# A recommendation tower on one core: three blocks of products laid out by DMAs, the dense part of a layer computed apart, the last block's upper layers in two halves

## The chip, the cores and the metric

The kernel runs on one core of a Trainium2 chip. The metric is the device time of one execution in microseconds (us), of which the median of several executions is taken. All engines of the core work at once: TensorE (PE in the profile, PEld its weight loads), VectorE (DVE), ScalarE (ACT), GpSimd (POOL), and SyncE (SP), which here only issues DMAs. They wait for each other by semaphores.

## The reference

All arithmetic is float32. The batch is 512 samples. `e` holds 26 embedding rows of 64 numbers for each sample, gathered from 26 tables.

```python
x = layer_norm(r_dense_t @ Wd.T, gd, bd)                  # 512 x 128, from 256 dense features
y = layer_norm(einsum('bnd,ed->bne', e, Ws), gs, bs)      # 26 rows of 128
y = einsum('bne,pn->bep', y, Wsi)                         # 26 rows mixed to 32
y = swapaxes(layer_norm(y, gsi, bsi), 1, 2)
T = concatenate([x[:, None, :], y], axis=1)               # 33 rows of 128 for each sample
Z = einsum('bnd,bmd->bnm', T, T)                          # products of all pairs of rows
out = layer_norm(Z[:, TRIL_I, TRIL_J] @ Wl.T, gl, bl)     # 528 products -> 512, the first 384 used
h = concatenate([out[:, :384], r_dense_t], axis=1)        # 640
h = maximum(h @ W_top1 + b_top1, 0)                       # 512
h = maximum(h @ W_top2 + b_top2, 0)                       # 256
y = h @ W_top3                                            # 1
```

## The kernel before

The batch is cut into 16 pieces of 32 samples (`PS`), and four pieces make a block of 128 samples (`NBLK` = 4 blocks). Every engine runs one loop, `for i in range(LOOPS)`, with a fixed order written out by hand, and the stages of a piece are spread over three turns of it. A turn of TensorE's loop is called loop i here; it begins with `weigh(i)`.

**The lower layers, piece by piece.** GpSimd gathers the rows of a piece (6 or 7 indirect DMAs of 128 rows each, 104 in all) and waits for nobody once the indices are there. TensorE transposes them (`turn`, L256), multiplies by a Gram matrix (`weigh`, L266), and VectorE gets the variance of each row from it (`row_variance`, L655 and L662) and scales the rows in place (`rows_scaled`, L669). TensorE mixes the rows (`mix`, L281, into `pU`) and embeds them (`embed`, L291, into `pY`). ScalarE squares the result (L514), VectorE adds the squares (`variance`, L676), ScalarE takes the root (L518), VectorE scales into `T` (`scaled`, L680 and L682), and TensorE forms the products of all pairs of rows of each sample (`interact`, L307, into `pZ`). ScalarE (`low_columns`, L525) and VectorE (`fold`, L690) copy the products of a piece into `zf`, four samples above each other on the partitions. In loop i, TensorE does `weigh(i)`, `embed(i - 1)`, upper work, `mix(i)`, `turn(i + 1)`, upper work, `interact(i - 1)`; VectorE does `row_variance(i)`, `fold(i - 2)`, `rows_scaled(i)`, `variance(i - 1)`, `scaled(i - 1)`, then upper work.

**The upper layers, block by block.** Block k starts in loop `first_upper(k)` = 4(k + 1) + 1, that is 5, 9, 13 and 17; the last lies behind all pieces. In four loops it does:

- `relay`: 24 matmuls with slices of the identity move the products of a block from `zf` to a layout with the products on the partitions and the 128 samples along the row (L318 for two single columns, L323 for the rest, into `pM`); VectorE copies the latter to `zr` (`relaid`, L698), ScalarE the former to `z9` (L530). Behind `turn`, the first half of `linear` (L335, L336: the layer of 528 to 512, as 20 matmuls of 128x128x128 in all)
- the second half of `linear`; ScalarE squares (L534); `squares_summed`, four matmuls with ones that add the squares over the partitions (L345); root (L540), and on VectorE, behind `scaled`, reciprocal and scaling (`upper_norm`, L703 and L705)
- `first_layer`, 20 matmuls of 128x128x128: 12 on the normalized 384 rows, 8 on the 256 dense features (L353); bias and ReLU in four ScalarE instructions (L545)
- `second_layer`, 8 matmuls (L361), ReLU (L551), `answer` (L368), copy to `ysb` (L556)

A float32 matmul of the program appears as two MATMUL records, each with a weight load. All upper matmuls of a block share one PSUM bank, `pM`. During the first loops the engines also prepare weights: among them `weight_sums`/`weight_rows` (L580, L740) in loop 2, `shift_rows` (L397), `single_rows`, and `offsets_folded` (L412: 12 matmuls with one moving column) in loop 4.

## Time and profile before

| | us |
|---|---|
| median of 3 runs | 204.03 (201.57 to 204.3) |
| the profiled execution's own time | 201.76 |
| its span, first to last instruction | 200.0 |

The profile comes from the profiled execution, so every duration below is to be compared with 200.0 and 201.76; the 1.76 us between the two lie outside the span.

### The profile page before, as it was taken

The page shows a single profiled execution, that of the slowest core. Times are in us where ns is not written, and L with a number is a line of the kernel's source. Part 1 is how long each engine was busy: PE and PEld are TensorE (multiplying, and loading weights), DVE is VectorE, ACT ScalarE, POOL GpSimd, SP SyncE. Part 2 cuts the span into 40 slices and gives each one's busy share as a digit, 9 for nine tenths or more (in the row PEclk, how much of TensorE's full clock was granted, in tenths as well). Part 3 has the DMA queues.
Part 4 walks back from the last instruction along what each step waited for, and adds up shares of the span by engine and source line. Part 5 has one row for each costly group of instructions (what it writes and reads, how often), then busy time and mean ns, then how long its engine had stood idle before and what let it go on. Part 6 is the DMA issues. An engine that isn't in the chain of part 4 may idle for free.

```text
span 200.0 us, 5323 instructions
## 1 busy us (share of the span) xinstructions
PE 158.7 (79%) x2297; PEld 124.0 (62%) x2297; DVE 110.4 (55%) x222; ACT 81.3 (41%) x173; POOL 99.3 (50%) x108
## 2 busy tenths in 40 slices
PE   0690596695499799979988997998899798588574
PEld 0270454443178578959766984977698595378573
DVE  3259706785988472866458286837647681610300
ACT  2021243538253743644663444366444537201021
POOL 3778777777777777777777777750000000000000
PEclk9997559999679589999999999999999999979789
DMA  5517128411111111111111111110000000000000
...
DMA packets 5946, 8.02 MB, mean 40 GB/s; under 512 B 2178, under 2 KB 3330, under 8 KB 5795
## 3 DMA queue, kind: packets, MB, share of 16 engines
...
HBM read 7.67 MB, written 0.00 MB: 38 GB/s over the span
## 4 chain that ended last, share of the span: by engine, by line
PE 57%; DVE 25%; ACT 11%; issue 5%; DMA 2%; SPq 1%
PE pM L353 10%; PE pM L335 8%; PE pV L266 7%; DVE T L682 6%; PE pZ L307 5%; PE pU L281 5%; PE pY L291 5%; PE pM L323 4%; DVE tvar L676 4%; ACT t L514 3%; DVE rvar L662 2%; PE pR L256 2%; DVE prod L655 2%; PE pY L422 2%; PE pM L336 2%
## 5 line engine op out<-in xcount | busy, mean ns | idle before, releaser
L238 POOL DMA_INDIRECT rows<-in_tables,idx x104 | 99.1, 953 | 34.3 <-issue 31.4
L655 DVE TENSOR_TENSOR prod<-pV,rows 128x192 f32<-128x192 f32 (+1 forms) x32 | 10.5, 369 | 32.3 <-PE pV L266 32.3
L281 PE MATMUL pU<-wexp,rows 128*64 128x192 f32 (+4 forms) x256 | 22.2, 320 | 5.4 <-DVE rows L669 5.4
L281 PEld LDWEIGHTS pU<-wexp,rows 128*64 128x64 f32 x256 | 18.8, 147 | 11.3 <-DVE rows L669 5.9
L266 PE MATMUL pV<-gram,rowsT 64*128 64x64 f32 x208 | 17.7, 301 | 5.7 <-ACT rowsT L491 5.7
L676 DVE TENSOR_REDUCE tvar<-t 128x32 f32<-128x1024 f32 x16 | 19.5, 1220 | 3.6 <-ACT t L514 2.5
L307 PE MATMUL pZ<-T 128*32 128x34 f32 x1024 | 13.8, 203 | 9.0 <-DVE T L682 4.5
L266 PEld LDWEIGHTS pV<-gram,rowsT 64*128 64x128 f32 x208 | 15.4, 208 | 8.3 <-issue 7.7
L507 ACT COPY pY<-bias 128x1024 f32<-128x1024 f32 x16 | 16.3, 1019 | 10.3 <-DVE bias L780 7.2
L291 PE MATMUL pY<-uT,wsg 64*128 64x512 f32 x64 | 19.4, 655 | 1.0 <-ACT pY L507 1.0
L682 DVE TENSOR_TENSOR T<-pY,trs 128x1024 f32<-128x1024 f32 x16 | 19.6, 1224 | 0.6
L307 PEld LDWEIGHTS pZ<-T 128*32 128x32 f32 x1024 | 11.6, 113 | 12.9 <-issue 7.4
L335 PE MATMUL pM<-zr,wg 128*128 128x128 f32 x128 | 17.3, 278 | 0.8 <-DVE zr L698 0.8
L335 PEld LDWEIGHTS pM<-zr,wg 128*128 128x128 f32 x128 | 15.5, 192 | 3.6 <-issue 2.3
L496 ACT ACTIVATE rsd<-rvar,eps 128x7 f32<-128x7 f32 (+1 forms) x16 | 4.8, 300 | 31.5 <-DVE rvar L662 31.5
L514 ACT ACTIVATE t<-pY 128x1024 f32<-128x1024 f32 x16 | 16.1, 1009 | 1.4 <-PE pY L291 1.4
L353 PE MATMUL pM<-zn,w_sb 128*128 128x128 f32 x96 | 14.6, 292 | 2.0 <-DVE zn L705 2.0
L353 PEld LDWEIGHTS pM<-zn,w_sb 128*128 128x128 f32 x96 | 12.9, 203 | 4.5 <-issue 2.3
L502 ACT COPY uT<-pU 128x512 f32<-128x512 f32 x16 | 9.3, 583 | 9.6 <-PE pU L281 9.5
L518 ACT ACTIVATE tsd<-tvar,eps 128x32 f32<-128x32 f32 x16 | 5.1, 322 | 16.3 <-DVE tvar L676 16.3
L353 PE MATMUL pM<-dense_sb,w_sb 128*128 128x128 f32 x64 | 10.6, 293 | 0.0
L256 PE MATMUL pR<-const,rows 128*128 128x128 f32 (+1 forms) x56 | 10.5, 308 | 0.0
(104 smaller groups left out, 209.5 us busy)
## 6 DMA issues: line engine op xcount, KB each, us to landing
rows<-in_tables,idx POOLq DMA_INDIRECT x104, 2.5
...
```

Source lines behind the costliest of these rows:

```text
L238: pool.indirect_dma_start(out=rows[:, g, :], out_offset=None, in_=tables, in_offset=bass.IndirectOffsetOnAxis(ap=idx[:, g:g + 1], axis=0), ...
L256: got = nc.tensor.transpose(pR[0:D * w, P * j:P * (j + 1)], rows[:, c:c + w, :], ident)
L266: got = mm(pV[:, 512 * h + D * j:512 * h + D * (j + 1)], rowsT[D * h:D * (h + 1), i % 2, P * j:P * (j + 1)], gram[D * h:D * (h + 1), :], s ...
L281: got = mm(pU[D * h:D * (h + 1), PJ * a:PJ * (a + w)], rows[:, chunk(i, c), :], wexp[:, c, k:k + w, :], start=n == 0, stop=n == len(both[0 ...
L291: got = mm(pY[:, 512 * h:512 * (h + 1)], wsg[D * h:D * (h + 1), :], uT[D * h:D * (h + 1), :], start=False, stop=True, skip_group_check=True)
L307: got = mm(pZ[PJ * s:PJ * (s + 1), NCOL * g:NCOL * (g + 1)], T[:, t, SC:], T[:, t, :], start=True, stop=True)
L335: mm(pM[:, P * m:P * (m + 1)], wg[:, c, P * m:P * (m + 1)], zr[:, c, :], start=c == 0, stop=False)
L353: got = mm(pM[:, P * m:P * (m + 1)], w1_sb[:, c, P * m:P * (m + 1)], rhs, start=c == 0, stop=c == NK - 1)
L507: a.copy(pY[:].rearrange("p (h n) -> p h n", h=2), bias[:].unsqueeze(1).to_broadcast([P, 2, SB * PJ])).then_inc(y_bias, 1)
L514: a.activation(t2[:].rearrange("p s q -> p (s q)"), pY[:], ACT.Square).then_inc(t_sq, 1)
L676: v.tensor_reduce(out=tvar[:], in_=t2[:], op=ALU.add, axis=AX.X).then_inc(t_var, 1)
L682: v.tensor_tensor(T[:, PS * i:PS * (i + 1), SC:], pY[:].rearrange("p (s q) -> p s q", q=PJ), trs[:].unsqueeze(2).to_broadcast([P, PS, PJ]) ...
```

## The change

- **Relay by DMA.** For the blocks 0, 1 and 2 the 24 matmuls, `relaid` and the copy of the single columns are gone. SyncE waits for the last `fold` of the block and issues 24 DMAs from `zf` to `z9` (8, of 32 partitions x 32 numbers) and to `zr` (16, of 32 partitions x 128 numbers). `linear` waits until all 24 have landed (`relayed[b]`). `zf` has the sample group as its innermost index now, so that the rows read by a DMA are contiguous.
- **Batches.** The upper layers go by `BATCHES` = (first piece, pieces): three of four pieces as before, and the last block as two of two pieces (64 samples), batches 3 and 4, which still use matmuls for the relay. With p the last piece of a batch, both halves of `linear` stand in loop p + 3, `squares_summed` and `first_layer` in loop p + 4, `second_layer` and `answer` in loop p + 5. Batch 4 and the rest of batch 3 stand behind the loops.
- **Squares.** VectorE adds the four groups of squares (`squares_added`, a reduction of 128x512 to 128x128), and one matmul with ones adds over the partitions. `squares_added` and `upper_norm` stand in the middle of VectorE's loop p + 4, ahead of `variance`.
- **Dense part.** `dense_layer(k)` multiplies the 256 dense features by their rows of `w1` for the four blocks in the loops 2 and 5; ScalarE keeps the result with the bias in `hd` (`dense_kept`). `first_layer` has 12 matmuls; VectorE adds `hd` (`dense_added`), and one ScalarE instruction is the ReLU.
- **Setup.** `w1` is loaded right behind the first loads; the offsets are folded in loop 1, the weights of `linear` are prepared in loop 3 rather than 2; the dense features' moments on VectorE and `dense_turned` stand in loop 0 behind the first rows. `T` is a ring of two blocks.

The core of the diff. Left out are the setup moves, `relay`, and functions that differ only in bank, width or buffer; unmarked lines are common to both:

```diff
-NK = 5
+NU, ND = USED // P, DENSE // P
+BATCHES = [(0, 4), (4, 4), (8, 4), (12, 2), (14, 2)]
+NRELAY = 3
...
+        T = sb("T", [P, 2 * P, NCOL])
+        zf = sb("zf", [P, 2, FC, BG])
...
+        zr = sb("zr", [P, 2, QC * P])
...
+        LOOPS = NPIECE + 2
+        LAST = len(BATCHES) - 1
+        def loop_of(b, stage):
+            p = sum(BATCHES[b]) - 1
+            if b < NRELAY:
+                return p + {"relay": 2, "linear": 3, "sums": 4, "first": 4, "second": 5, "answer": 5}[stage]
+            if b < LAST:
+                return p + {"relay": 2, "linear": 3, "sums": 3, "first": 4, "second": 4, "answer": 4}[stage]
+            return p + 2
+        def width(b):
+            return PS * BATCHES[b][1]
+        def of_batch(b, row):
+            k, g = BATCHES[b][0] // PPB, NG * (BATCHES[b][0] % PPB)
+            return row[:, P * k:P * (k + 1)].rearrange("p (s g) -> p s g", s=4)[:, :, g:g + NG * BATCHES[b][1]]
+        def bank(b):
+            return pM if b < NRELAY else pR if b < LAST else pU
...
+            for b in range(NRELAY):
+                sp.wait_ge(z_fold, sum(BATCHES[b]))
+                if b >= 2:
+                    sp.wait_ge(l_done, 2 * (b - 1))
+                for s in range(4):
+                    for q in range(2):
+                        sp.dma_start(z9[PJ * q:PJ * (q + 1), P * b + BG * s:P * b + BG * (s + 1)],
+                                     zf[PJ * s:PJ * (s + 1), b % 2, q, :]).then_inc(relayed[b], 16)
+                    for q in range(4):
+                        sp.dma_start(zr[PJ * q:PJ * (q + 1), b % 2, P * s:P * (s + 1)],
+                                     zf[PJ * s:PJ * (s + 1), b % 2, SC + QC * q:SC + QC * (q + 1), :]
+                                     ).then_inc(relayed[b], 16)
+            sp.wait_ge(o_sb, len(BATCHES))
...
+            def linear(b, part):
                 if part == 0:
-                    pe.wait_ge(m_sb, k + 1)
-                    pe.wait_ge(n_sb, k + 1)
+                    if b < NRELAY:
+                        pe.wait_ge(relayed[b], 16 * 24)
+                        if b >= 1:
+                            pe.wait_ge(o_sb, b)
+                    else:
+                        pe.wait_ge(m_sb, b - NRELAY + 1)
+                        pe.wait_ge(n_sb, b - NRELAY + 1)
+                w = width(b)
+                z = zr[:, b % 2, 0:QC * w].rearrange("p (s c g) -> p c s g", s=4, c=QC)
                 for m in range(2 * part, 2 * part + 2):
+                    to = bank(b)[:, w * m:w * (m + 1)]
                     for c in range(QC):
-                        mm(pM[:, P * m:P * (m + 1)], wg[:, c, P * m:P * (m + 1)], zr[:, c, :], start=c == 0, stop=False)
-                    got = mm(pM[:, P * m:P * (m + 1)], w9c[:, P * m:P * (m + 1)], z9[:, samples(k)],
-                             start=False, stop=True)
+                        mm(to, wg[:, c, P * m:P * (m + 1)], z[:, c], start=c == 0, stop=False)
+                    got = mm(to, w9c[:, P * m:P * (m + 1)], of_batch(b, z9), start=False, stop=True)
...
+            def squares_summed(b):
+                pe.wait_ge(l_sum, b + 1)
+                w = width(b)
+                mm(bank(b)[:, 3 * w:4 * w], ones[:], uss[:, b % 2, 0:w], start=True, stop=True).then_inc(q_done, 1)
+            def first_layer(b):
+                pe.wait_ge(l_sb, b + 1)
+                w = width(b)
                 for m in range(H1 // P):
-                    for c in range(NK):
-                        rhs = zn[:, c, :] if c < USED // P else dense_sb[:, c - USED // P, samples(k)]
-                        got = mm(pM[:, P * m:P * (m + 1)], w1_sb[:, c, P * m:P * (m + 1)], rhs,
-                                 start=c == 0, stop=c == NK - 1)
+                    for c in range(NU):
+                        got = mm(bank(b)[:, w * m:w * (m + 1)], w1_sb[:, c, P * m:P * (m + 1)],
+                                 zn[:, b % 2, w * c:w * (c + 1)], start=c == 0, stop=c == NU - 1)
...
+                for b in range(len(BATCHES)):
+                    if i == loop_of(b, "second") and b < NRELAY:
+                        if b == 0:
                             pe.wait_ge(ld_w2, 16)
+                        if i == NPIECE:
+                            interact(i - 2)
+                        second_layer(b)
+                    if i == loop_of(b, "linear") and b < LAST:
+                        if b == 0:
+                            pe.wait_ge(hd_sb, NBLK)
+                            pe.wait_ge(wg_ready, QC)
+                        linear(b, 0)
+                    if i == loop_of(b, "sums") and b < NRELAY:
+                        squares_summed(b)
+                    if i == loop_of(b, "relay") and NRELAY <= b < LAST:
+                        relay(b)
                 if i < NPIECE:
                     if i == 0:
                         pe.wait_ge(wexp_ready, 1)
                     mix(i)
                 if i + 1 < NPIECE:
                     turn(i + 1)
+                if i == 0:
+                    dense_turned()
+                if i == 1:
+                    offsets_folded()
+                if i == 2:
+                    dense_layer(1)
+                if i == 5:
+                    dense_layer(3)
+                for b in range(len(BATCHES)):
+                    if i == loop_of(b, "first") and b < NRELAY:
+                        if b == 0:
+                            pe.wait_ge(w1_ready, 1)
+                        first_layer(b)
+                    if i == loop_of(b, "answer") and b < NRELAY:
+                        answer(b)
+                    if i == loop_of(b, "linear") and b < LAST:
+                        linear(b, 1)
+                if 0 <= i - 1 < NPIECE and i != NPIECE - 1:
+                    if (i - 1) % PPB == 0:
+                        pe.wait_ge(xcol_sb, (i - 1) // PPB + 1)
                     interact(i - 1)
+            squares_summed(LAST - 1)
+            relay(LAST)
+            first_layer(LAST - 1)
+            linear(LAST, 0)
+            linear(LAST, 1)
+            second_layer(LAST - 1)
+            squares_summed(LAST)
+            answer(LAST - 1)
+            first_layer(LAST)
+            second_layer(LAST)
+            answer(LAST)
...
+                    act.wait_ge(relayed[k - 2], 16 * 24)
+                a.copy(zf[:, k % 2, :, g:g + NG],
+                       pZ[:, 0:SIDE].rearrange("p (g n) -> p n g", n=NCOL)[:, 0:FC, :]).then_inc(z_low, 1)
...
+            def squares_added(b):
+                dve.wait_ge(l_sq, b + 1)
+                w = width(b)
+                v.tensor_reduce(out=uss[:, b % 2, 0:w], in_=usq[:, b % 2, 0:4 * w].rearrange("p (m n) -> p n m", n=w),
+                                op=ALU.add, axis=AX.X).then_inc(l_sum, 1)
+
+            def upper_norm(b):
+                dve.wait_ge(l_std, b + 1)
+                w = width(b)
+                v.reciprocal(urs[:, b % 2, 0:w], usd[:, b % 2, 0:w]).then_inc(l_inv, 1)
+                dve.wait_ge(l_inv, b + 1)
+                v.tensor_tensor(zn[:, b % 2, 0:NU * w].rearrange("p (m n) -> p m n", n=w),
+                                bank(b)[:, 0:NU * w].rearrange("p (m n) -> p m n", n=w),
+                                urs[:, b % 2, 0:w].unsqueeze(1).to_broadcast([P, NU, w]), ALU.mult).then_inc(l_sb, 1)
+
+            def dense_added(b):
+                dve.wait_ge(h1_done, b + 1)
+                k, g, n = BATCHES[b][0] // PPB, NG * (BATCHES[b][0] % PPB), NG * BATCHES[b][1]
+                v.tensor_tensor(h1[:, b % 2, 0:4 * width(b)].rearrange("p (m s g) -> p m s g", s=4, g=n),
+                                bank(b)[:, 0:4 * width(b)].rearrange("p (m s g) -> p m s g", s=4, g=n),
+                                hd[:, :, samples(k)].rearrange("p m (s g) -> p m s g", s=4)[:, :, :, g:g + n],
+                                ALU.add).then_inc(h1_add, 1)
...
+            for i in range(LOOPS):
                 if i < NPIECE:
                     row_variance(i)
+                if 0 <= i - 2 < NPIECE and i != NPIECE:
                     fold(i - 2)
+                if i == 0:
+                    dense_moments()
+                for b in range(NRELAY):
+                    if i == loop_of(b, "sums"):
+                        squares_added(b)
                 if i < NPIECE:
                     rows_scaled(i)
+                if i == 0:
+                    dense()
+                if i == 1:
+                    offsets_folded()
+                for b in range(NRELAY):
+                    if i == loop_of(b, "sums"):
+                        upper_norm(b)
                 if 0 <= i - 1 < NPIECE:
                     variance(i - 1)
+                if i == NPIECE:
+                    fold(i - 2)
+                for b in range(NRELAY, LAST):
+                    if i == loop_of(b, "relay"):
+                        relaid(b)
                 if 0 <= i - 1 < NPIECE:
                     scaled(i - 1)
+                if i == NPIECE:
+                    squares_added(LAST - 1)
+                for b in range(NRELAY):
+                    if i == loop_of(b, "first"):
+                        dense_added(b)
                 if i == 1:
                     columns()
+                if i == 3:
                     weight_rows()
                     shift_rows()
+                if i == 4:
                     single_rows()
```

The order on SyncE's queue. Before, behind the first loads (`hi_sb` and `wlx_sb` are the last two of them):

```order
L219 DMA hi_sb<-in_hi 128x16
L219 DMA wlx_sb<-in_wlx 32x512
L221 DMA wl_sb<-in_wl 128x2048
L225 DMA w_sb<-in_w 128x512 x5
L227 DMA w_sb<-in_w 128x4x256
L229 DMA out_y<-ysb 1x512
```

And now, up to the first of the eight groups that make the rest of the first batch's relay and both others:

```order
L243 DMA hi_sb<-in_hi 128x16
L243 DMA wlx_sb<-in_wlx 32x512
L246 DMA w_sb<-in_w 128x512 x5
L248 DMA wl_sb<-in_wl 128x2048
L250 DMA w_sb<-in_w 128x4x256
L258 DMA z<-zf 32x32 x2
L261 DMA zr<-zf 32x128 x4
```

The five loads of `w1` moved ahead of `wl`. The last two rows stand there four times for each of three batches: 24 DMAs in a row.

TensorE's rows at loop 14. Before, from the end of loop 13 (`linear`'s first half, `interact(12)`) through `weigh(14)` (L266) and `embed(13)` (L291) to `linear`'s second half:

```order
L335 MATMUL pM<-zr,wg 128x128 x4
L336 MATMUL pM<-z,w9c 128x128
L307 MATMUL pZ<-T 32x34 x32
L266 MATMUL pV<-gram,rowsT 128x64 x7
L291 MATMUL pY<-uT,wsg 128x512 x2
L335 MATMUL pM<-zr,wg 128x128 x4
L336 MATMUL pM<-z,w9c 128x128
```

Now, from `turn(14)` and `interact(12)` (L341) at the end of loop 13 through `weigh(14)` (L302), `embed(13)` (L327), the first half of `linear` (L383, L384) and the head of `mix(14)`:

```order
L292 MATMUL pR<-const,rows 64x128
L341 MATMUL pZ<-T 32x34 x32
L302 MATMUL pV<-gram,rowsT 128x64 x7
L327 MATMUL pY<-uT,wsg 128x512 x2
L383 MATMUL pM<-zr,wg 128x128 x4
L384 MATMUL pM<-z,w9c 128x128
L383 MATMUL pM<-zr,wg 128x128 x4
L384 MATMUL pM<-z,w9c 128x128
L317 MATMUL pU<-wexp,rows 64x160
```

`linear` of the third block now begins in loop 14, behind `embed(13)` and ahead of `mix(14)`, and its first matmul is the one that waits for the 24 DMAs.

TensorE's last rows. Before, all behind `interact(15)`, with the relay (L318, L323) and both layers at 128 columns; its last ones:

```order
L345 MATMUL pZ<-usq,ones 128x128 x4
L353 MATMUL pM<-zn,w_sb 128x128 x3
L353 MATMUL pM<-dense_sb,w_sb 128x128 x2
...
L361 MATMUL pM<-h,w_sb 128x128 x8
L368 MATMUL pM<-h,cols 1x128 x2
```

Now, from `interact(15)`; banks `pR` and `pU` hold the batches 3 and 4:

```order
L341 MATMUL pZ<-T 32x34 x32
L391 MATMUL pR<-uss,ones 128x64
L356 MATMUL pZ<-zf,const 32x16 x8
L362 MATMUL pU<-zf,const 32x64 x16
L398 MATMUL pR<-zn,w_sb 128x64 x12
L383 MATMUL pU<-zr,wg 128x64 x4
...
L407 MATMUL pR<-h,w_sb 128x64 x8
L391 MATMUL pU<-uss,ones 128x64
L415 MATMUL pR<-h,cols 1x64 x2
L398 MATMUL pU<-zn,w_sb 128x64 x12
L407 MATMUL pU<-h,w_sb 128x64 x8
L415 MATMUL pU<-h,cols 1x64 x2
```

Matmuls of batch 3 stand between those of batch 4, and each has 64 moving columns where it had 128.

VectorE's rows in loop 15 now (before, L703 and L705 stood behind `scaled`, and L345's squares needed no row here):

```order
L780 TENSOR_REDUCE rvar<-prod 128x6
L809 COPY_PREDICATED zf<-hi_sb,pZ 128x16x8
L821 TENSOR_REDUCE uss<-usq 128x128
L785 RECIPROCAL rrs<-rsd 128x6
L787 TENSOR_TENSOR rows<-rows,rrs 128x384
L827 RECIPROCAL urs<-usd 128x128
L829 TENSOR_TENSOR zn<-pM,urs 128x384
L794 TENSOR_REDUCE tvar<-t 128x32
```

Three instructions moved or came in ahead of `tvar`, the first link of the chain to `T`.

## Rows read from the trace of the kernel before

**Rows 1.** The page's part 2: busy tenths and TensorE's clock in 40 slices.

```profile
PE   0690596695499799979988997998899798588574
PEclk9997559999679589999999999999999999979789
```

**Rows 2.** Timeline, loop 12 and the head of 13: start us, us, engine, line, what.

```profile
132.15 1.10 PE L266 MATMUL pV<-gram,rowsT 64*128 64x64 f32 x14
...
139.19 0.77 PE L307 MATMUL pZ<-T 128*32 128x34 f32 x64 [0.54 <-DVE T L682]
...
139.88 0.89 PE L266 MATMUL pV<-gram,rowsT 64*128 64x64 f32 x12
...
141.94 0.30 DVE L690 COPY_PREDICATED zf<-hi_sb,pZ 128x128 f32<-128x128 int32 x1
```

**Rows 3.** Timeline, TensorE in the loops 13 to 15: relay, linear, mix, turn, weigh.

```profile
142.77 2.11 PE L323 MATMUL pM<-zf,const 128*32 128x128 f32 x30
...
151.46 1.16 PE L335 MATMUL pM<-zr,wg 128*128 128x128 f32 x8
...
153.88 1.25 PE L281 MATMUL pU<-wexp,rows 128*64 128x160 f32 x16
...
155.07 0.55 PE L256 MATMUL pR<-const,rows 128*128 128x128 f32 x3
...
158.67 0.89 PE L266 MATMUL pV<-gram,rowsT 64*128 64x64 f32 x12
```

**Rows 4.** Timeline of SyncE's queue: start us, us of the issue.

```profile
4.49 0.43 SPq L219 DMA_DIRECT2D wlx_sb<-in_wlx  x1
14.68 0.34 SPq L221 DMA_DIRECT2D wl_sb<-in_wl  x1
28.27 2.23 SPq L225 DMA_DIRECT2D w_sb<-in_w  x5
```

**Rows 5.** The page's part 6 and its like: DMAs, KB, us to landing.

```profile
ws_sb<-in_ws_t SPq DMA_DIRECT2D x1, 64.0 KB, 1.9
...
hi_sb<-in_hi SPq DMA_DIRECT2D x1, 8.0 KB, 4.6
```

**Rows 6.** Stretches of 2 us (PE, PEld, DVE, ACT, POOL busy; granted clock; DMA share, GB/s).

```profile
52.00:54.00 2.00, 0.34 (x2) 0.00 (x0) 1.79 (x6) 0.84 (x2) 1.67 (x2) 0.50 0.18 33
...
56.00:58.00 2.00, 1.99 (x34) 1.20 (x34) 1.92 (x3) 0.88 (x2) 1.41 (x2) 0.51 0.13 28
```

**Rows 7.** Groups by shape: busy us, mean ns; idle before, releaser.

```profile
L662 DVE TENSOR_REDUCE rvar<-prod 128x7 f32<-128x448 f32 x8 | 5.0, 620 | 0.3
L703 DVE RECIPROCAL urs<-usd 128x128 f32<-128x128 f32 x4 | 3.8, 952 | 11.2 <-ACT usd L540 11.2
L705 DVE TENSOR_TENSOR zn<-pM,urs 128x384 f32<-128x384 f32 x4 | 2.2, 557 | 0.1
```

**Rows 8.** Timeline, TensorE: matmuls with one moving column; a mix at half clock.

```profile
60.54 2.75 PEld L412 LDWEIGHTS pM<-cols,w_sb 128*128 128x128 f32 x24 [0.86 <-DVE w9c L756]
...
54.33 2.29 PE L281 MATMUL pU<-wexp,rows 128*64 128x96 f32 x16 [1.99 <-DVE rows L669]
```

**Rows 9.** Timeline, early: the first rows copied, the first block's last fold, `weigh(9)`.

```profile
19.65 0.56 ACT L491 COPY rowsT<-pR 128x512 f32<-128x512 f32 x1
...
70.19 0.30 DVE L690 COPY_PREDICATED zf<-hi_sb,pZ 128x128 f32<-128x128 int32 x1
...
104.01 0.89 PE L266 MATMUL pV<-gram,rowsT 64*128 64x64 f32 x12
```

**Rows 10.** Timeline of the last stretch: interact, first layer, second layer, last copy.

```profile
173.50 0.86 PE L307 MATMUL pZ<-T 128*32 128x34 f32 x64 [0.54 <-DVE T L682]
...
187.12 1.17 PE L353 MATMUL pM<-zn,w_sb 128*128 128x128 f32 x6 [2.04 <-DVE zn L705]
...
194.71 2.05 PE L361 MATMUL pM<-h,w_sb 128*128 128x128 f32 x16 [1.23 <-ACT h L545]
...
198.11 0.26 ACT L556 COPY ysb<-pM 1x128 f32<-1x128 f32 x1 [0.69 <-PE pM L368]
```

362 lines of the change are left out of this document (180 added, 182 removed).

## The prediction

> **What bounds the kernel now.** I read four views in this order. The page's slices come first: from about 70 us on TensorE is busy 8 to 10 tenths of every slice, except at the end, and its clock is full in the middle and low in three places: early, from 50 to 70 us, and at the end [rows 1]. Then the timeline of one light loop: from `weigh(12)` at 132.15 to `weigh(13)` at 139.88 it takes 7.7 us, and `interact` waits in it for VectorE's `T`, not for matmuls [rows 2]. So 7.7 us is what the chain over VectorE and ScalarE allows (0.3 less with six chunks in a piece instead of seven), and only TensorE's work beyond it costs time. Then the spacing of whole blocks: `weigh(9)` at 104.01 [rows 9], `weigh(13)` at 139.88 [rows 2], `weigh(15)` at 158.67 [rows 3]. A block takes 35.9 us where four light loops would take 30.2; so all that emptying TensorE can give in the steady part is some 5.5 us a block. The two loops 13 and 14, which hold the relay and `linear`, take 18.8 us together. Last, the tail: from `weigh(15)` to the end of the last copy (198.11 + 0.26) it is 39.7 us, and behind `interact(15)` everything is one chain in which engines take turns [rows 10].
>
> **The relay of three blocks by DMA.** It removes 24 matmuls of the program, 2.5 us of TensorE with the single columns [rows 3], and `relaid`. In their place stands a queue. SyncE issues one DMA after the other; behind an idle time one issue took 0.34 us, in a row 0.43, and the five loads of `w1` took 2.23 us, which is 0.33 + 4 x 0.43 and small gaps: 0.45 us a DMA [rows 4]. The length of an issue did not follow the size: 32 rows of 2 KB took 0.43 as well. The last of 24 is thus issued 23 x 0.45 = 10.4 us after the fold, and lands about 1.9 us later (64 KB into SBUF), or 4.6 in the worst case of the early queue [rows 5]. With 0.1 us for the wait, D = 12.4 us from `fold(p)` to `relayed`. Bounds: every issue at the idle 0.34 and a landing of 1.3 (less than any row, since these DMAs are smaller) give 9.5; 0.6 an issue and a late landing give 18. None of the rows shows a DMA from SBUF to SBUF; I take 12.4, since the row of `w1` is the nearest: equal DMAs in a row.
>
> How much of D is covered? `fold` ends 2.4 us into loop p + 2 (141.94 + 0.30 against 139.88) [rows 2]. TensorE reaches `linear` in loop p + 3, 1.95 us after that loop's start (in before, `linear` at 151.46 stands as far behind the weigh of its loop), so after 7.4 - 2.4 + 1.95 = 7.0 us. It then waits 12.4 - 7.0 = 5.4 us. Behind the waiting matmul stand `mix`, `turn`, the other half of `linear` and `interact`; ScalarE's `uT` waits for `mix`, and so the next loop's `embed` for both. Nothing takes TensorE's place. From the fold to the start of loop p + 4 the time is D + 2.2 (half of `linear`: 20 records at 0.11) + 1.2 (mix) + 0.6 (turn) + 2.2 + 0.7 (interact) = D + 6.9 = 19.3 [rows 3].
>
> First the row, then the rule: an issue on SyncE took 0.43 to 0.45 us here [rows 4]. The Trainium skill, "DMA: Bandwidth & Descriptors", section "Anatomy of one DMA — SWDGE (gpsimd) path", puts the sequencer's dispatch at about 50 ns within a fixed cost of about 2 us; it speaks of GpSimd's path. By it, estimated, 24 DMAs would be there 24 x 0.05 + 2 = 3.2 us after the fold, and the wait would be nothing; that is the rival "no wait" below.
>
> **The clock after the wait.** In before, TensorE idled from 47.9 to 50.8 and was little used up to 54.3; its granted clock was 0.50 (the lower level, 1.2 GHz) in 52 to 54 and still in 56 to 58, though it was busy all through the latter [rows 6], and a `mix` took 2.29 us [rows 8] where it takes 1.25 [rows 3]. A wait of 5.4 us is longer than that idle time. Three times a stretch at half clock should follow, some of it within the wait itself. I take 4 us of work at half speed, 2.0 us lost a block; bounds 0 and 3.3 (6.5 us at half clock, about the length of the low stretch from 51.5 to 58).
>
> **Loop p + 4.** `squares_added` reduces 512 columns; 448 take 0.62 [rows 7], so 0.65. It stands ahead of `rows_scaled`, and `urs` (0.95) and `zn` (0.56) now stand ahead of `variance` instead of behind `scaled`: the chain to `T` grows by 0.65 + 1.5, from 7.4 to 9.6 us. TensorE's 12 matmuls of `first_layer` (24 x 0.11 = 2.65) fit in it. The dense addition behind `scaled` hides beside `interact` and `weigh` (1.6 us). Three of four matmuls with ones fall away, hidden. Loop p + 5 stays at 7.7: the second layer fitted in loop 12 too.
>
> **Blocks.** After, from the fold: 12.4 + 6.9 + 2.0 + 9.6 + 7.7 = 38.6 to the start of loop p + 6, and 2.4 more from one block's loop to the next: 41.0. Before, the same stretches: from the fold at 70.19 + 0.30 to 104.01 [rows 9], 33.5; 35.9; and for loops 13 and 14, 18.8 against 2.4 + 12.4 + 6.9 + 2.0 = 23.7. The sums: +5.1, +5.1, +4.9.
>
> **The setup and the dense parts.** `rowsT` of the first piece waited to 19.65 [rows 9] for the dense moments, which now come later: the first `mix` is 3 to 4 us earlier. `offsets_folded` (24 records, 2.75 us [rows 8]) then stands ahead of `interact(0)` and VectorE waits for it ahead of `variance(0)`, which gives that back. The four dense layers add 4 x 16 x 0.11 = 7 us of TensorE in the loops 2 and 5, and 16 ScalarE instructions of about 0.3; the weight preparation stands a loop later, and half of the former half-clock stretch stays. In sum I put `fold(3)` 1.0 us later than before (bounds -4 and +4).
>
> **The last block in halves.** A matmul with half as many moving columns is not half as long. 24 weight loads of 128x128 with one moving column took 2.75 us, 0.115 us each [rows 8], against 0.11 to 0.12 with 128 columns (16 records in 2.05) [rows 10]. So `linear`, 40 records, stays at 4.4 us for 64 samples, and the block's matmuls are now paid twice. From the start of loop 15: `squares_summed(2)` waits for `squares_added` to 3.4; relay(3), 2.0 (32-column weights, so a little under the 2.5 of before); mix to 6.6; `T(14)` at 8.8, the bias, then `embed(15)` to 11.1. Now `interact(14)`, `second_layer(2)` (2.0), `linear(3)` (2 x 2.2) and `answer(2)` (0.6) stand ahead of `interact(15)`: 18.9 us, though `T(15)` is ready at 15.5; before it began at 14.8 (173.50 - 158.67). From there: `interact` 0.75, copies to `zf` 0.75, relay(4) 2.0, `first_layer(3)` 2.65 (covers `relaid`), `linear(4)` 4.4, `second_layer(3)` 2.0 (covers the squares), sum 0.25, root, reciprocal and scaling of 64 columns 1.4, first layer 2.65, addition and one ReLU 0.95, second layer 2.0, ReLU 0.65, answer and copy 0.75: 21.3, where before it was 24.9. The first layer alone gives 3.7 of the savings, since before it ran at half clock for a while (187.12 to 193.5). The tail is 18.9 + 21.3 = 40.2 + 0.1 for gaps, against 39.7: +0.6. It would be 7 less if matmuls of 64 columns took half.
>
> By the Trainium skill, "TensorE: Matmul & The Clock Gate", section "LDWEIGHTS (loading the stationary operand)", a load's time goes with its columns alone, 107 ns for 128: the rule speaks against this part of the change, and the row gives 0.115.
>
> **The sum.** 1.0 + 5.1 + 5.1 + 4.9 + 0.6 = 16.7. The profiled execution's span of 200.0 becomes 216.7, its time 201.76 becomes 218.5. That execution lies 1.1% below the median of 204.03; I forecast 218. About 2% either way is what a measurement of this kernel can tell from no change: above 208.1 is slower, below 200 faster.
>
> **The rivals.**
> - No wait: the queue is much quicker than its rows say, and D is under 7.0, the point from which this decides. Then the two loops take 7.4 + 8.95, each block saves 5.4 of the wait and 2.0 of the clock: 218.5 - 3 x 7.4 = 196.3, and on the median's scale 198.6, faster. For it: TensorE does lose 2.5 us of relay a block. Against: [rows 4]. Chance 0.12.
> - A shorter wait (D about 9.5, 2.5 us a block, no fall of the clock): 218.5 - 6.0 - 8.7 = 203.8, no change. 0.12.
> - The wait as computed, but the clock stays up: 212.5. 0.16.
> - Matmuls of 64 columns stream at half the time: 211.5. Against it stands the row with one column. 0.08.
> - DMAs out of SBUF take longer, 0.6 us an issue or late landings, D about 16: 218.5 + 11 = 229. 0.08.
> - The forecast: 0.44, with its own range 213 to 224.
>
> Left out at both ends are most of the first and a part of the longest: 201 to 228. Faster 0.12, same 0.13, slower 0.75.
>
> **What would show it.** On SyncE, 24 rows at a pitch of 0.45 us after each of three folds; three waits of TensorE of about 5 us ahead of `linear`, ended by a DMA; a granted clock of 0.5 behind each; loops 7, 11 of about 9.6 us; 0.11 us a record in the 64-column matmuls; `interact(15)` late behind `linear(3)`. A pitch under 0.25 us would make the whole forecast wrong, and so would a wait that is there but swallowed by another one later in the same loop.

## The result and the profile after

The changed kernel takes 243.05 us (median of 10, 241.19 to 249.91) against 202.89 us of the kernel before (median of 10 beside it, 201.35 to 207.0): a ratio of 1.196, 95% interval 1.189 to 1.202. The forecast was 218 us with a range of 201 to 228. The direction was right, the size was not, and the time lies outside the range. The profiled execution took 240.43 us, with a span of 238.6. Executions in which the chip ran every kernel slower are left out of the ratios, and where a time below is called undisturbed, they are left out of it too.

The page of the changed kernel answers to [rows 1] and shows where TensorE's share went: its slices, the chain (part 4), the group of `linear` (part 5: busy time, mean ns, idle time ahead and what ended it) and the DMAs of `zr` (us to landing).

```profile
PE   1975976999289706979854089797621979899885
PEclk9996595899859955979999559999955599999955
...
PE 47%; DVE 20%; SPq 18%; ACT 6%; issue 5%; DMA 4%
...
L383 PE MATMUL pM<-zr,wg 128*128 128x128 f32 x96 | 17.7, 345 | 28.8 <-DMA zr<-zf 28.8
...
zr<-zf SPq DMA_DIRECT2D x48, 16.0 KB, 1.8
```

Three holes stand in TensorE's line behind the setup (the 0 of slice 15, the 0 of slice 23, the 2 and 1 of slices 30 and 31), and each stands over two or three 5s in the clock line. SyncE, which held 1% of the chain before, holds 18% of it now. TensorE waited 28.8 us for `zr`, in three waits.

SyncE's own queue during the second relay, grouped by line: start, us, what.

```profile
121.03 1.14 SPq L258 DMA_DIRECT2D z<-zf  x2
122.21 2.50 SPq L261 DMA_DIRECT2D zr<-zf  x4
...
126.02 3.08 SPq L261 DMA_DIRECT2D zr<-zf  x4
...
134.22 2.49 SPq L261 DMA_DIRECT2D zr<-zf  x4
```

Four issues take 2.50 us: 0.62 each, where [rows 4] had 0.43 to 0.45 for loads from DRAM. (These prices are a group's length divided by its issues; a single row here is 0.59 us long, and the next begins 0.63 us after it.) One issue in this block took 1.2 us, and each of the other two blocks has one such late issue as well. The last ends at 136.71, and by the page (1.8 us to landing) its data are there at about 137.9, when `linear` begins. The same stretch on TensorE, from `linear` to the next loop's `weigh`, answers to [rows 3]:

```profile
137.94 2.08 PE L383 MATMUL pM<-zr,wg 128*128 128x128 f32 x8 [9.81 <-DMA zr<-zf]
...
140.24 1.91 PE L383 MATMUL pM<-zr,wg 128*128 128x128 f32 x8
...
142.41 1.25 PE L317 MATMUL pU<-wexp,rows 128*64 128x160 f32 x16
...
143.98 1.06 PE L383 MATMUL pM<-zr,wg 128*128 128x128 f32 x8
...
147.01 0.89 PE L302 MATMUL pV<-gram,rowsT 64*128 64x64 f32 x12
```

And the clock of these stretches (stretch, its length, busy us and instructions of PE, PEld, DVE, ACT, POOL, then the granted clock), which answers to [rows 6]:

```profile
128.00:130.00 2.00, 0.13 (x1) 0.00 (x0) 1.77 (x6) 0.88 (x2) 1.43 (x2) 1.00 0.27 50
...
134.00:136.00 2.00, 0.00 (x0) 0.00 (x0) 0.00 (x0) 0.00 (x0) 0.00 (x0) 0.50 0.16 29
...
140.00:142.00 2.00, 2.00 (x12) 2.00 (x11) 0.00 (x0) 0.00 (x0) 0.00 (x0) 0.50 0.00 0
142.00:144.00 2.00, 2.00 (x23) 1.80 (x23) 0.00 (x0) 0.28 (x1) 0.00 (x0) 0.94 0.04 8
```

From 134 to 136 us none of the five engines works: SyncE's queue is the only thing that runs. The clock has fallen to its lower level (0.50) by then, and the first half of `linear` runs at it: eight records in 2.08 us, against 1.06 in the second half.

The tail, on TensorE, from `linear` of the last block's first half on, answers to [rows 10]:

```profile
207.59 1.00 PE L383 MATMUL pR<-zr,wg 128*128 128x64 f32 x8
...
212.77 0.77 PE L341 MATMUL pZ<-T 128*32 128x34 f32 x64
...
215.76 2.89 PE L398 MATMUL pR<-zn,w_sb 128*128 128x64 f32 x24 [0.56 <-DVE zn L829]
...
226.51 4.43 PE L398 MATMUL pU<-zn,w_sb 128*128 128x64 f32 x24 [0.19 <-DVE zn L829]
231.91 3.68 PE L407 MATMUL pU<-h,w_sb 128*128 128x64 f32 x16 [0.96 <-ACT h L627]
```

Eight records with 64 columns take 1.00 us here and 1.00 to 1.10 in the block's other groups, as those with 128 do (1.06). At the end both layers of the second half run mostly at half clock (0.50 from 228 us on): 4.43 us against 2.89 for the same 24 records.

### The profile page after: what moved, and what is told of

Read it like the earlier page. It is cut to its first block, busy times and chain, and to the rows that moved or that the text cites. A ratio compares the mean times of both kernels' runs of the same rounds, so it can differ in the third digit from the quotient of the medians.

```text
span 238.6 us, 5338 instructions
## 1 busy us (share of the span) xinstructions
PE 169.8 (71%) x2263; PEld 134.6 (56%) x2263; DVE 114.0 (48%) x232; ACT 84.3 (35%) x181; POOL 99.1 (42%) x108
## 4 chain that ended last, share of the span: by engine, by line
PE 47%; DVE 20%; SPq 18%; ACT 6%; issue 5%; DMA 4%
SPq L261 12%; PE pM L383 7%; SPq L258 6%; PE pU L317 5%; PE pV L302 4%; DVE T L801 3%; DVE tvar L794 3%; PE pZ L341 3%; PE pY L327 3%; PE pR L292 2%; DVE rvar L780 2%; DMA zr<-zf 2%; DVE prod L773 2%; PE pU L398 2%; PE pM L427 2%
## 5 line engine op out<-in xcount | busy, mean ns | idle before, releaser
L383 PE MATMUL pM<-zr,wg 128*128 128x128 f32 x96 | 17.7, 345 | 28.8 <-DMA zr<-zf 28.8
L383 PEld LDWEIGHTS pM<-zr,wg 128*128 128x128 f32 x96 | 16.2, 255 | 32.0 <-DMA zr<-zf 21.5
L317 PE MATMUL pU<-wexp,rows 128*64 128x192 f32 (+4 forms) x256 | 23.3, 331 | 10.1 <-DVE rows L787 10.1
L317 PEld LDWEIGHTS pU<-wexp,rows 128*64 128x64 f32 x256 | 19.8, 152 | 16.9 <-DVE rows L787 9.7
L327 PE MATMUL pY<-uT,wsg 64*128 64x512 f32 x64 | 21.6, 708 | 1.8 <-ACT pY L587 1.8
L341 PE MATMUL pZ<-T 128*32 128x34 f32 x1024 | 14.1, 205 | 8.1 <-DVE T L801 4.7
L341 PEld LDWEIGHTS pZ<-T 128*32 128x32 f32 x1024 | 11.8, 115 | 12.1 <-issue 8.2
L302 PE MATMUL pV<-gram,rowsT 64*128 64x64 f32 x208 | 17.4, 298 | 0.8 <-ACT rowsT L571 0.8
L302 PEld LDWEIGHTS pV<-gram,rowsT 64*128 64x128 f32 x208 | 15.1, 204 | 2.2 <-issue 1.2
L292 PE MATMUL pR<-const,rows 128*128 128x128 f32 (+1 forms) x56 | 11.2, 324 | 0.0
L787 DVE TENSOR_TENSOR rows<-rows,rrs 128x448 f32<-128x448 f32 (+1 forms) x16 | 9.5, 594 | 0.6
L571 ACT COPY rowsT<-pR 128x512 f32<-128x512 f32 (+1 forms) x16 | 8.6, 539 | 3.1 <-PE pR L292 3.1
L780 DVE TENSOR_REDUCE rvar<-prod 128x7 f32<-128x448 f32 (+1 forms) x16 | 9.4, 586 | 0.6
```

Of the source, the lines that this page charges most:

```text
L292: got = nc.tensor.transpose(pR[0:D * w, P * j:P * (j + 1)], rows[:, c:c + w, :], ident)
L302: got = mm(pV[:, 512 * h + D * j:512 * h + D * (j + 1)], rowsT[D * h:D * (h + 1), i % 2, P * j:P * (j + 1)], gram[D * h:D * (h + 1), :], s ...
L317: got = mm(pU[D * h:D * (h + 1), PJ * a:PJ * (a + w)], rows[:, chunk(i, c), :], wexp[:, c, k:k + w, :], start=n == 0, stop=n == len(both[0 ...
L327: got = mm(pY[:, 512 * h:512 * (h + 1)], wsg[D * h:D * (h + 1), :], uT[D * h:D * (h + 1), :], start=False, stop=True, skip_group_check=True)
L341: got = mm(pZ[PJ * s:PJ * (s + 1), NCOL * g:NCOL * (g + 1)], T[:, t, SC:], T[:, t, :], start=True, stop=True)
L383: mm(to, wg[:, c, P * m:P * (m + 1)], z[:, c], start=c == 0, stop=False)
```

## The experiments

The edits are shortened: comments and words in them stand for index ranges and for lines left out. Ratios are to the kernel before, run on the same chip; where microseconds of two experiments are compared, the chips can differ. The kernel before took 202.9 us (undisturbed median) on the chip of the whole-block run and 202.8 and 202.6 on those of the runs behind it, so this matters little.

**Two DMAs in place of 24.**

```
-  24 x sp.dma_start(z9[...] / zr[...], zf[...])          # per block
+  sp.dma_start(z9[0:64, P * b:P * (b + 1)], zf[0:64, b % 2, 0:QC, :])
+  sp.dma_start(zr[:, b % 2, :], zf[:, b % 2, SC:, :])
```

> The changed kernel with the 24 DMAs of each relaid block replaced by two that carry the same bytes (zf's four-product part into zr in one of 128 partitions, its single columns in one of 64). The values land in another order than the reference wants, so the upper layers compute on mixed-up products; every instruction of the other engines stays. Theory A, the wait is the serial time of SyncE's 24 issues: from the first issue to the linear's start falls from 17 us to about 2 x 0.65 + 2 = 3.3 us, which is shorter than the 7.9 us for which the linear comes later anyway, so TensorE's wait of 9.6 us per block goes, with it most of the half-speed stretch behind it; 243 - 3 x 9.6 - 3 x 2 = about 208 us, 203 to 211. Rival B, the cost is the placing of the linear and the upper stages one loop later and the added work on VectorE (dense part, squares): the waits go but the time stays above 225 us. Rival C, the landing of many small pieces on the DMA engines: the two DMAs carry four times as many pieces each and land after 8 us or more, and the time stays above 225 us as well.

Measured: 202.94 us with a span of 201.1 in the one undisturbed execution (median of four 207.21; ratio 1.026, interval 1.000 to 1.053, so no clear difference from the kernel before). Its SyncE rows, the same place:

```profile
108.80 0.46 SPq L256 DMA_DIRECT2D z<-zf  x1
109.31 0.60 SPq L257 DMA_DIRECT2D zr<-zf  x1
```

Its clock line:

```profile
PEclk9997599559996589999999999999999999999955
```

The wait for `zr` is gone from its list of waits and the steady part has no 5 left. Against the changed kernel's span the difference is 37.5 us, and it lies where the relays are: `weigh(7)` comes at 88.75 and not 99.94 (11.2 less), four loops later another 12.9, four more 12.8, and the tail 0.7. So a relayed block cost 11.2 to 12.9 us, of which 9.6 is the wait and the rest the slow matmuls behind it. Theory A held; B and C fell: the DMA of 256 KB landed in 2.4 us.

**The same 24 DMAs, read from DRAM.**

```
-  zf[PJ * s:PJ * (s + 1), b % 2, ...]
+  wlx[0:PJ, P * s:P * (s + 1)]                           # z9: BG columns
```

> The changed kernel with its 24 DMAs per block, same targets and same number of bytes, but read from a DRAM tensor (wlx) and not from zf in SBUF; the values that the upper layers see are not the products. Theory A1, an issue that reads SBUF is what takes 0.62 us against the 0.43 to 0.45 of the loads from DRAM: the spacing falls to 0.45 us, 24 issues take 10.8 us, first issue to linear 12.8 us, and the time falls by about 3 x 4.3 = 13 us to 228 to 231 us. Theory A2, the small tile (32 partitions, 128 to 512 bytes in a row) or the two-part address makes it 0.62: spacing and time stay, 240 to 244 us.

Measured: 229.29 us undisturbed (of two executions; the other took 240.99). SyncE's rows, and from the list of waits (total us, times, longest) the first:

```profile
75.05 1.81 SPq L261 DMA_DIRECT2D zr<-in_wlx  x4
```

```profile
PE pM L383 <- DMA zr<-in_wlx: 18.5, 3, 6.6
```

Four issues in 1.81 us, 0.45 each; TensorE waits 6.2 us a block and not 9.6, near the 5.4 that the prediction had computed. A1 held: with the same target in SBUF, the source alone moves the price of an issue, and 0.17 us on each of 3 x 24 issues is 11 us of this kernel's time (240.43 - 229.29, one execution each).

**Prices of issues by kind**, in groups on SyncE's idle queue in the kernel before.

```
+  for n in range(6): sp.dma_start(sd[32 rows, 32 columns], sa[0:32, 0:32]) ...
+  sp.wait_ge(kinds[0], 16 * 6)                           # and eight more kinds
```

> The kernel before with groups of DMAs added on SyncE's queue while it is idle (behind the fold of the offsets), each group of one kind and finished before the next begins, to read the time of one issue by kind: 32 x 32 and 32 x 128 from SBUF, the same from DRAM, 128 x 128 from SBUF and from DRAM, 32 x 512 from DRAM and from SBUF. If the source in SBUF sets the price, the SBUF kinds show 0.62 us and the DRAM kinds 0.44; if it is the number of rows, the 32-partition kinds all differ from the 128-partition kinds; if it is the size, 32 x 512 differs from 32 x 32. The time of the kernel is not the question; unused by any engine, they should leave it at 201 to 206 us.

Measured (206.63 us in its one run). Start, us, what:

```profile
67.53 3.74 SPq L233 DMA_DIRECT2D sd<-sa  x6
...
79.06 3.48 SPq L241 DMA_DIRECT2D sd<-in_wlx  x6
...
86.74 1.35 SPq L246 DMA_DIRECT2D sd<-in_wlx  x3
89.46 2.46 SPq L249 DMA_DIRECT2D sd<-sa  x4
...
98.04 1.73 SPq L255 DMA_DIRECT2D sd<-in_wlx  x4
101.31 2.47 SPq L258 DMA_DIRECT2D sd<-sa  x4
106.91 1.77 SPq L261 DMA_DIRECT2D sd<-in_wl  x4
```

From SBUF (`sa`): 32 x 32, 32 x 128, 128 x 128 and 32 x 512 cost 0.62, 0.59 to 0.62 (two groups of three, 1.78 and 1.86), 0.62 and 0.62 us. From DRAM: 0.45 (32 x 128), 0.43 (32 x 512) and 0.44 (128 x 128); 32 x 32 came to 0.58 on the mean of six. Neither rows nor bytes move the price. That group and two not shown (2.60 for three, 3.04 for four) are longer by 0.8 to 1.3 us than 0.44 an issue makes them: in each of the three, one issue took 1.1 to 1.7 us, and most of the others the 0.42 to 0.44 of their kind. All targets here lie in SBUF, so what this shows is the price of SBUF to SBUF against DRAM to SBUF. The run by way of DRAM below has the third pair, SBUF to DRAM, and it isn't dear: 0.34 us behind an idle queue, where an SBUF to SBUF issue behind an idle queue took 0.46 to 0.60 (the runs above) and a load from DRAM 0.30 to 0.39. So the dear case is the one with both ends in SBUF, and not every read of SBUF; no experiment was made for this pair alone.

**All blocks relayed by matmuls, the rest of the change kept.**

```
-  if i == loop_of(b, "relay") and NRELAY <= b < LAST: relay(b)
+  if i == loop_of(b, "relay") and b < LAST: relay(b)     # relaid, single_columns too
-  to = pM                                                # dense layers 2 and 3
+  to = pM if k < 2 else pR                               # in loop 4
```

> The changed kernel with the relay of all blocks done by TensorE's matmuls again (the DMAs undone), and everything else of the change kept: dense part early and added by VectorE, squares summed by VectorE, last block in two halves. It computes the whole reference. If the relay by DMAs is the whole loss: no wait of 9.6 us, TensorE has 24 more small matmuls per block (about 2.9 us each block at full clock), so 243 - 28.8 - 6 - 3.5 (early) + 8 = about 205 to 213 us by these rows; and from the side of the kernel before, 203 less 4 dense matmuls x 2 per block (8 x 0.45 x 4 = 14 us of TensorE work, moved and not removed) gives 199 to 204. I take 203. If the other parts carry a loss of their own, it stays above 213.

Measured: 210.55 us, ratio 1.040 (1.035 to 1.045). I had taken 203; it lies within the wider of my two sums, 205 to 213. So the relay by DMA is most of the loss (32 to 33 us of 40), and what is left comes to some 8 us. Not all of these are the other parts' own: the edit also moves dense layers 2 and 3 into loop 4, and in this run's profile (of a disturbed execution, 215.2 us) `weigh(5)` begins at 77.10, where it begins at 70.81 in the changed kernel.

**The relay in two hops by way of DRAM**, seven DMAs.

```
+  sp.dma_start(scratch[b], zf[:, b % 2, :, :]).then_inc(spilled, 16)
+  sp.wait_ge(spilled, 16 * (b + 1))
+  src = scratch[b].rearrange("(s p) f g -> p s (f g)", s=4)
+  sp.dma_start(zr[32 rows of q, b % 2, :], src[:, :, at:at + P])          # x4
+  sp.dma_start(z9[32 rows of q, P * b:P * (b + 1)], src[:, :, ...])       # x2
```

> The changed kernel with each relaid block moved in two hops of few DMAs: one writes zf's block (128 partitions, 2304 bytes each) to a scratch tensor in DRAM, SyncE waits for it, then six read it back in the permuted order into zr and z9. It computes the whole reference. Theory A (the serial issues were the wait): 0.62 + 2 + 6 x 0.45 + 2 = 7.3 us from the first issue to the linear, just under the 7.9 us or so for which the linear comes later anyway, so no wait, and the time of the run with two DMAs, 203 to 209 us. Rival: the scattered read (rows of 128 and 512 bytes, 4 pieces in each of 32 partitions) lands slowly, or the write to DRAM and the read of it need more than 2 us each; then TensorE waits some 2 to 5 us a block and it comes to 210 to 220 us.

Measured: 207.99 us, ratio 1.021 (1.010 to 1.031); it computes the same function as the changed kernel and is 35 us faster. SyncE's rows, and the wait that is left:

```profile
112.01 0.34 SPq L258 DMA_DIRECT2D scratch<-zf  x1
114.35 1.73 SPq L263 DMA_DIRECT2D zr<-scratch  x4
116.12 0.91 SPq L266 DMA_DIRECT2D z<-scratch  x2
```

```profile
PE pM L387 <- DMA z<-scratch: 1.5, 3, 0.8
```

From the first issue to `linear` it is 7.7 us (77.26 to 84.93 in block 0): two landings (2.1 and 2.0 us) are cheaper than 24 issues. Theory A held.

**24 DMAs, and a loop more to hide them** (blocks 0 and 1).

```
+  if b < NRELAY - 1:
+      return p + {"relay": 2, "linear": 4, "sums": 5, "first": 5, "second": 6, "answer": 6}[stage]
```

> The changed kernel with its 24 DMAs, and blocks 0 and 1 with the linear and all behind it one more loop later (block 2 unchanged, the kernel's end leaves no loop for it). Theory A: the 17 us from first issue to linear are then covered by two loops of about 7.7 us each, the wait for blocks 0 and 1 falls from 9.7 us to 1 to 3 us, block 2 keeps its 9.3 us; 243 - 2 x 8 - 2 x 2 of clock = 223, 219 to 228 us. Rival: while SyncE issues, its DMAs or its queue slow the others down, or the upper work costs as much one loop later; then above 230 us.

Measured: 229.19 and 226.62 us, ratio 1.120 (1.104 to 1.137). Three first halves of `linear`:

```profile
92.11 2.05 PE L385 MATMUL pM<-zr,wg 128*128 128x128 f32 x8 [0.66 <-DMA zr<-zf]
...
133.04 2.08 PE L385 MATMUL pM<-zr,wg 128*128 128x128 f32 x8 [3.41 <-DMA zr<-zf]
...
172.64 2.08 PE L385 MATMUL pM<-zr,wg 128*128 128x128 f32 x8 [10.45 <-DMA zr<-zf]
```

The waits fell by 14.3 us in all (28.8 to 14.5), the time by 15 (243.05 to 227.91): the waits went nearly as expected, the clock's part hardly came back (each of these groups still ran at half clock), and so it came to the edge of my 219 to 228. The rival, above 230 us, was wrong.

**The dense part late again**, on the kernel by way of DRAM.

```
-  for c in range(NU): ...                                # first layer
+  for c in range(NU + ND): ... of_batch(b, dense_sb[:, c - NU, :])
-  dense_layer(0..3), dense_kept, dense_added
```

> As the run by DRAM, with the dense part of the first layer back in the upper layers (each first layer has its 8 matmuls on the dense features again, its offsets are added by ScalarE's relu, and the early layers, hd and VectorE's additions are gone). It computes the whole reference. In the run with two DMAs, weigh(0) to weigh(9) took 90.9 us against 83.7 before, with loops 1 to 3 longer by 5.3 us and TensorE at half clock there. Theory D, that is the dense part's 32 early matmuls and their waits for hd: the early part falls by 5 us or so and each upper block grows by about 8 x 0.12 = 1 us less 0.9 us of VectorE's addition; 4 to 5 us faster than the run by DRAM. Rival W, the early loops are long by the setup moved into them (dense normalisation in loop 0, offsets in loop 1, weight rows in loop 3), which stays here: no more than 2 us faster, or equal.

Measured: 214.75 us in the one undisturbed execution of four (median 218.55), so slower by 7 us and not faster by 4; one execution is thin ground for the size. The early part did fall, as theory D had it, but by less: from `weigh(2)` to `weigh(5)` it took 29.5 us and not 32.8. In the sum both theories were wrong. In loop p + 4 the first layer begins behind `zn`, which is late there, and its 20 matmuls (40 records at 0.11) then stand ahead of `interact`: that loop took 12.6 and 11.2 us (blocks 0 and 1) where 12 matmuls gave 9.9 and 9.7, and the tail 51.2 for 43.8; a part of this is clock (0.852 in that profile, which is of a disturbed execution, 0.887 in the other), and how large a part isn't shown. Doing the dense part early is the part of the change that pays, by some 7 us in these executions.

**The last block whole**, on the kernel by way of DRAM.

```
-  BATCHES = [(0, 4), (4, 4), (8, 4), (12, 2), (14, 2)]
+  BATCHES = [(0, 4), (4, 4), (8, 4), (12, 4)]
```

> As the run by DRAM, with the last block whole, its upper layers behind the last interact as one chain (relay by matmuls, linear, squares, first, second, answer, each once with 128 samples). It computes the whole reference. I had charged the halves with plus 0.6 us in the tail by their rows; the tail from weigh(15) to the end was 43.2 us in the changed kernel and 39.7 before, and in the run with two DMAs 44.1 of a span against 41.3. If the halves are worth nothing or cost (twice the instructions, each at the same price whatever its width, as rows show for 64 and 128 columns), the whole block gives 0 to 4 us less; if their overlap hid work, it gives 2 to 6 us more.

Measured: 202.48 and 202.15 us undisturbed (median of four 205.04), against 207.99: some 5.5 us less. From `weigh(15)` to the span's end it is 200.7 - 161.42 = 39.3 us, with halves 206.4 - 162.59 = 43.8: 4.5 us of the difference. The other 1.2 us of the two spans lies ahead of `weigh(15)`, where the edit changes nothing. TensorE in the whole block:

```profile
189.65 4.38 PE L400 MATMUL pU<-zn,w_sb 128*128 128x128 f32 x24 [2.04 <-DVE zn L823]
195.47 2.05 PE L409 MATMUL pU<-h,w_sb 128*128 128x128 f32 x16 [1.44 <-ACT h L625]
```

and in the halves, the second one:

```profile
195.28 3.46 PE L402 MATMUL pU<-zn,w_sb 128*128 128x64 f32 x24 [0.19 <-DVE zn L833]
199.70 3.68 PE L411 MATMUL pU<-h,w_sb 128*128 128x64 f32 x16 [0.96 <-ACT h L631]
```

The halves do hide waits (0.19 for 2.04, 0.96 for 1.44), but there are two of each layer. The clock has a part in both: the first layer of the whole block (4.38 us for 24 records) and the second layer of the halves (3.68 for 16, against 2.05) ran mostly at half clock.

**Two orders inside the whole-block kernel.** First the fold of the offsets on VectorE, moved behind the scaling of piece 0:

```
-  if i == 1: offsets_folded()                            # ahead of variance(0)
+  if i == 1: offsets_folded(); columns()                 # behind scaled(0)
```

> The whole-block run with one line of VectorE moved: in loop 1 the fold of the offsets (b1p, which waits 5.5 us for 24 matmuls of TensorE) behind the variance and the scaling of piece 0, where it stood ahead of them. In the whole-block run the sum of piece 0's squares begins at 33.81, 5.2 us after its input was there at 28.66, and interact(0) waits 3.5 us for it. If that order is where the changed kernel's earlier start (4.6 us) is lost, interact(0) starts at the end of the offset matmuls (33.7) and not at 37.2, and the run is 3 to 3.5 us faster, 199 us. Rival: the early part is bound later anyway (dense layers on TensorE at half clock, weight rows on VectorE in loop 3, which ends near 50 in every kernel with them); then less than 1 us.

Measured: 194.6 to 195.0 us undisturbed, ratio 0.960 (0.945 to 0.975). What stood in the way, in the whole-block run:

```profile
30.92 2.78 PE L473 MATMUL pM<-cols,w_sb 128*128 128x1 f32 x24
33.73 0.16 DVE L837 TENSOR_TENSOR b1p<-pM,cols 128x4 f32<-128x4 f32 x1 [5.55 <-PE pM L473]
33.81 1.21 DVE L788 TENSOR_REDUCE tvar<-t 128x32 f32<-128x1024 f32 x1
...
37.17 1.14 PE L343 MATMUL pZ<-T 128*32 128x34 f32 x64 [3.47 <-DVE T L795]
```

With the line moved (an execution of 204.5 us, at 0.874 of the clock, the only one profiled):

```profile
27.32 1.22 DVE L788 TENSOR_REDUCE tvar<-t 128x32 f32<-128x1024 f32 x1
...
30.95 5.19 PE L473 MATMUL pM<-cols,w_sb 128*128 128x1 f32 x24
36.07 0.99 PEld L343 LDWEIGHTS pZ<-T 128*32 128x32 f32 x64
```

`tvar` comes 6.5 us earlier and `interact(0)` waits for nothing, but here the 12 matmuls of the offsets (24 records) ran at half clock, 5.19 us for 2.78, and ate most of it. `weigh(5)` begins at 70.61 there, 1.2 us earlier than in the whole-block run (71.81). The gain of 7.4 us, more than the 3.5 of the wait, is then in part clock; how much, that profile can't say, and no undisturbed execution of this version was profiled. The profile of the version with both edits, below, has the same early part and says more.

Second, the squares summed by TensorE:

```
-  mm(bank(b)[:, 3 * w:4 * w], ones[:], uss[:, b % 2, 0:w], start=True, stop=True)
+  for m in range(UO // P): mm(..., ones[:], usq[:, b % 2, w * m:w * (m + 1)], start=m == 0, stop=m == 3)
```

> The whole-block run with the squares summed by TensorE again (4 matmuls from usq and not VectorE's tensor_reduce and one matmul). There TensorE waits 1.5 us for uss in each of three blocks and 1.7 us in the tail, 6.3 us in all. If that wait is on the path, 4 x (1.55 - 3 x 0.11) = 4.9 us faster, 197 to 198 us. Rival: VectorE's queue passes the wait on (the deviation and the scaling of the outputs come as late as before, since VectorE is behind by then), and first_layer waits for zn in place of it; then 0 to 2 us.

Measured: 196.0 to 197.4 us, ratio 0.968 (0.951 to 0.985): 5.4 less than 202.3, a little more than the waits. With the sum on VectorE:

```profile
94.36 0.49 PE L393 MATMUL pM<-uss,ones 128*128 128x128 f32 x2 [1.53 <-DVE uss L815]
```

and on TensorE, which waits for nothing there:

```profile
90.75 1.16 PE L394 MATMUL pM<-usq,ones 128*128 128x128 f32 x8
```

**Both together**, and once more, in more executions.

> Both edits together, on the whole-block run. If both waits are on the path and independent, 202.3 - 3.3 - 4.9 = 194 us, 192 to 197, which is faster than the kernel before; if the early order only moves its wait, 197 to 199.

> The kernel with both edits once more, with more rounds for an interval. Its first four times lay between 189.5 and 200.0, and only its profiled run was granted 0.98 of the clock, so that profile is of a run luckier than the rest. If the two edits add up (7.3 us of the offsets moved, 5 us of the squares, from 202.3), most of its undisturbed runs lie at 190 to 192 us, a ratio of 0.94 to the kernel before; if the early half-speed stretch comes back in most runs, 195 us and 0.96.

Measured: 189.54 and 191.69 us undisturbed the first time, 193.3 to 194.1 the second; ratio 0.959 (0.949 to 0.969). It is faster than both kernels. Whether the two edits add up is open: the first two executions lie where a full sum puts them (190 to 192 us), the three of the second time, from which the ratio comes, are hardly faster than the offsets moved alone (194.6 to 195.0). The execution of 189.54 us had this clock line:

```profile
PEclk9999999999996699999999999999999999999999
```

The line shows one low place, but its start can't be trusted: TensorE's rows before 30 us are at half clock, though the line has 9 there. From about 31 us on they are at full clock:

```profile
21.24 2.29 PE L321 MATMUL pU<-wexp,rows 128*64 128x160 f32 x16 [3.48 <-DVE rows L784]
...
31.87 2.74 PE L476 MATMUL pM<-cols,w_sb 128*128 128x1 f32 x24
34.54 0.77 PE L343 MATMUL pZ<-T 128*32 128x34 f32 x64
```

So with the line moved and the clock full, the offsets take 2.74 us, `interact(0)` begins at 34.54 and not 37.17, and `weigh(5)` at 64.90 and not 71.81. In the two profiles with the line moved in which the offsets ran at half clock, `weigh(5)` begins at 70.61 (offsets alone) and 70.91 (both edits, 197.61 us); with the line where it was and the squares on TensorE, at 71.10. So in these profiles the wait by itself gives about 1 us of the 7, and the rest comes where the half-clock stretch from about 31 to 45 us stays away. The two of them are of disturbed executions, and why the stretch stays away in some executions is not shown.

## Why the prediction was wrong

The mechanism was right in each of its links: SyncE's queue, three waits ahead of `linear` ended by a DMA, half clock behind them, no gain from narrow matmuls. The step that failed is a term of the sum that was mis-sized, the price of an issue in D, taken at 0.45 us: it was 0.62 to 0.63, D came to 17.2 us and not 12.4, and over three blocks that is 14.4 of the 21.9 us by which the sum missed, 12.3 of them by the price alone. The prediction names the case itself, as a rival at 0.08 with a price of 11 us: "DMAs out of SBUF take longer, 0.6 us an issue or late landings". With the measured D and all else as forecast the sum would be 232.9, still above the range of 201 to 228; the rest of the miss is in the clock, the early part and the tail.

- **D, from the fold to relayed.** Forecast 12.4 us; measured, from SyncE's first issue to `linear`, 17.5, 16.9 and 17.2. The issue took 0.62 to 0.63 us where I took 0.45 from `w1` loads [rows 4]; the landing (1.8) was right. 24 issues at 0.17 more are 4.1 us a block, and one late issue in each (0.5 to 0.75 us more than the others) the rest. The run from DRAM shows the term alone: 13.1 us from first issue to `linear`, 6.2 us of wait. The wait was forecast at 5.4 and came to 9.6. The prediction's upper bound for D, 18 us, held. I had written that no row showed a DMA from SBUF to SBUF, and then took the value of the nearest row and not one between the bounds.
- **The clock.** Forecast 2.0 us a block. From `linear` to the next `weigh` (forecast 6.9 at full clock) it took 8.4, 9.1 and 9.9, so 1.5, 2.2 and 3.0. The bound of 3.3 held. In block 0's loop p + 4 the clock, full again from 96 to 104 us, fell once more (0.50 from 106 to 108), and that loop took 11.0 us against 9.7 for block 1. The prediction had no term for this.
- **Loop p + 4 and p + 5.** 9.67 and 7.74 us (block 1) against 9.6 and 7.7: right, by the chain that the prediction gave, but the first in part by luck. `squares_added` took 1.02 us and not 0.65, and the terms around it were a little shorter than taken.
- **The blocks.** +11.1, +9.9 and +10.6 us where +5.1, +5.1 and +4.9 stood. 4.5 to 5.1 us of each is D.
- **Early.** `fold(3)` came 3.5 us later, not 1.0, inside the bounds. The start gained 4.2 us (`weigh(0)` at 16.20 for 20.36) and lost it by loop 2, since VectorE's `offsets_folded` holds `variance(0)`. The prediction saw that wait and its effect. That the version without it comes out 7 us faster it didn't see, and most of these 7 us are clock, as far as the profiles of other versions show.
- **The tail.** +3.5, not +0.6. `interact(15)` stood 18.94 us behind `weigh(15)`, as forecast (18.9). Behind it 24.3 us were needed, not 21.3: 1.5 in the first layer and 1.7 in the second are half clock, which the sum had only taken away from the kernel before. The halves cost 4.5 us in the tail against the whole block.
- **The other rivals.** "The clock stays up", "64 columns take half", "no wait" and "a shorter wait" fell with the profile above. The Trainium skill's figure of 50 ns for a dispatch ("DMA: Bandwidth & Descriptors", section "Anatomy of one DMA — SWDGE (gpsimd) path") is given for GpSimd's path. It was no price for an issue on SyncE's queue, where the shortest in any trace here took 0.29 us.
- **The scale.** The sum stands on the profiled execution. The rival "no wait" was moved up to the median's scale and the forecast was not; on that scale it would have been 221 us, which changes nothing in the verdict.

The gaps of the terms add up to the miss: 4.8 x 3 for D, 2.1 for clock and order in the blocks, 2.5 early, 2.9 in the tail: 21.9, and 218.5 + 21.9 = 240.4, the profiled execution's time. They must, since the stretches follow each other without a gap; the sum says where the miss lies, not why.
